# Moving the set-up of two weight matrices inside a four-layer graph network kernel

**Profile.** One profiled execution on the slowest core, in us unless ns is written; L12 is line 12 of the kernel. 1 busy time (PEld: TensorE's weight loads), 2 busy tenths in 40 slices (PEclk: granted clock), 3 DMA queues, 4 the chain that ended last, 5 costly groups with the idle time before them and its releaser, 6 DMA issues.

```text
span 2770.2 us, 58709 instructions
## 1 busy us (share of the span) xinstructions
PE 2700.3 (97%) x20992; PEld 2477.8 (89%) x20992; DVE 2348.8 (85%) x8054; ACT 2336.0 (84%) x6156; POOL 1047.3 (38%) x1298
## 2 busy tenths in 40 slices
PE   4899999999999999999999999999999999999988
PEld 4799999999999999999999999999999999999986
DVE  6688888888888888888888888888888888888876
ACT  3688888888888888888888888888888888888876
POOL 2333433433433433433433433433433433433433
PEclk8999999999999999999999999999999999999999
DMA  3000000000000000000000000000000000000000
GB/s 118 1 9 9 16 17 9 16 17 9 16 17 9 17 17 9 17 17 9 16 17 9 17 16 9 16 15 10 17 11 14 16 9 17 16 9 13 9 5 16
DMA packets 24594, 43.34 MB, mean 16 GB/s; under 512 B 3696, under 2 KB 6512, under 8 KB 24304
## 3 DMA queue, kind: packets, MB, share of 16 engines
q1 hardware_dynamic: 24304, 39.60, 4.3%
HBM read 22.81 MB, written 16.78 MB: 14 GB/s over the span
## 4 chain that ended last, share of the span: by engine, by line
PE 94%; DVE 3%; ACT 2%; POOL 1%; issue 0%; DMA 0%; POOLq 0%; SPq 0%; DVEq 0%
PE banks L904 18%; PE banks L898 18%; PE banks L899 17%; PE banks L891 16%; PE banks L916 13%; PE banks L1133 4%; PE banks L1114 4%; PE banks L979 2%; PE banks L1144 1%; PE banks L999 1%; DVE probs_t L657 0%; DVE probs L766 0%; ACT probs L570 0%; DMA probs_t<-in_L_gnn_a_dram 0%; DVE probs L810 0%
## 5 line engine op out<-in xcount | busy, mean ns | idle before, releaser
L916 PE MATMUL banks<-ident,probs 128*128 128x128 f32 x3072 | 450.6, 277 | 28.6 <-DVE probs L766 15.8
L916 PEld LDWEIGHTS banks<-ident,probs 128*128 128x128 f32 x3072 | 351.5, 141 | 61.2 <-DVE probs L766 24.5
L465 POOL TENSOR_TENSOR var_eps<-mean_var,eps 128x2 f32<-128x2 f32 x256 | 61.1, 239 | 864.8 <-DVE mean_var L754 864.8
L891 PE MATMUL banks<-h_buf,probs_t 128*128 128x256 f32 x1536 | 377.3, 382 | 1.0 <-ACT probs_t L576 0.8
L483 POOL TENSOR_TENSOR hid_low<-hid_t,hid_high 128x512 fp32r<-128x512 f32 x128 | 165.4, 1292 | 448.1 <-ACT hid_high L546 448.1
L891 PEld LDWEIGHTS banks<-h_buf,probs_t 128*128 128x128 f32 x1536 | 273.6, 191 | 29.9 <-ACT probs_t L576 2.0
L898 PE MATMUL banks<-w_full_high,hid_high 128*128 128x258 f32 (+1 forms) x1024 | 268.7, 295 | 7.8 <-DVE w_full_low L664 7.6
L570 ACT ACTIVATE probs<-probs,shift 128x256 f32<-128x256 f32 x512 | 256.8, 509 | 10.2 <-DVE probs L801 2.4
L899 PE MATMUL banks<-w_full_low,hid_high 128*128 128x258 f32 (+1 forms) x1024 | 257.3, 283 | 0.0
L625 ACT ACTIVATE probs<-probs,top 128x256 f32<-128x256 f32 x512 | 254.3, 501 | 1.7 <-DVE top L851 1.7
L801 DVE SCALAR_TENSOR_TENSOR probs<-probs 128x256 f32<-128x256 f32 x512 | 197.7, 418 | 25.0 <-ACT probs L564 19.9
(11 more groups left out here) (170 smaller groups left out, 9366.1 us busy)
## 6 DMA issues: line engine op xcount, KB each, us to landing
out_dram<-y_out SPq DMA_DIRECT2D x64, 256.0 KB, 2.1
x_even<-in_x_dram SPq DMA_DIRECT2D x32, 256.0 KB, 2.8
x_odd<-in_x_dram SPq DMA_DIRECT2D x32, 256.0 KB, 2.7
probs_t<-in_L_gnn_mlp_w_dram SPq DMA_DIRECT2D x2, 512.0 KB, 7.3
probs<-in_L_gnn_W_fc_dram SPq DMA_DIRECT2D x1, 1024.0 KB, 8.8
y_out<-in_L_gnn_W_dram SPq DMA_DIRECT2D x2, 256.0 KB, 5.4
probs_t<-in_L_gnn_a_dram SPq DMA_DIRECT2D x2, 256.0 KB, 6.9
hid_t<-in_L_gnn_a_fc_dram SPq DMA_DIRECT2D x1, 512.0 KB, 8.9
```

What stands on the lines that cost most here:

```text
L891: mm = pe.matmul(out, a, b, start=(k == 0), stop=(k == len(lhs) - 1))
L916: tr = pe.transpose(bank[:, b * 2 * P + a * P:b * 2 * P + (a + 1) * P], src[:, a, b * P:(b + 1) * P], ident[:, :])
```

**Timings so far.**

| | before |
|---|---|
| median of 3 runs | 2772.68 us |
| the profiled execution | 2772.29 us |
| its span | 2770.2 us |
| TensorE matmuls busy | 2700.3 us (97%) |
| VectorE busy | 2348.8 us (85%) |
| ScalarE busy | 2336.0 us (84%) |
| GpSimd busy | 1047.3 us (38%) |
| TensorE busy in 30 to 40 / 40 to 50 / 50 to 60 us | 7.07 / 2.62 / 7.98 us |
| granted TensorE clock in these | 0.53 / 0.67 / 0.77 |

**Reference program.**

```python
# layer 0 (slope 0.01, relu at the end); layer 2 is like it (slope 0.2, elu)
h = jnp.matmul(inp, W)
e_src = jnp.einsum('bnf,f->bn', h, a[:256, 0])
e_dst = jnp.einsum('bnf,f->bn', h, a[256:, 0])
e = leaky_relu(e_src[:, :, None] + e_dst[:, None, :])
attention = softmax(where(adj == 0, NEG_INF, e)); h_prime = attention @ h
# layer 1
out = relu(x @ mlp1_w + mlp1_b); residual = out
out = elu(_gat(out, None, W_fc, a_fc)) + residual
out = relu(out @ mlp2_w + mlp2_b); residual = out
out = relu(elu(_gat(out, adj, W_hand, a_hand)) + residual)
# the network; layer 3: q, k, v, 4 heads, masked softmax, Wo, layer norm
x = x + layer(maximum(_layernorm(x), 0.0))      # four times
```

**Patch.** Four pieces of set-up stand at other places, and the dictionary's keys now name the sample too. The operations themselves are the same.

- GpSimd: W_fc's remainders follow those of W0 and mlp1_w, ahead of the first sample's layer-1 rstd. They stood ahead of its hid_low.
- ScalarE: W_fc's rounding stands ahead of the first sample's layer-0 turn_probs. It stood behind it, ahead of the layer-1 turn.
- VectorE: W0's folds stand ahead of the first norm_low, and the six mask operations, which stood ahead of these folds, stand ahead of the first spread.
- VectorE: W_fc's folds stand ahead of the second sample's layer-0 norm_low, right behind its normalise. They stood behind that norm_low, ahead of the first sample's hid_low.

```diff
--- before.py
+++ after.py
@@ -406,8 +406,8 @@
             assert set(steps) == {step for _, step, i in timetable(engine)}, engine
             left = dict(setup)
             for first, step, i in order(engine, SAMPLES):
-                if first == 0 and (step, i) in left:
-                    left.pop((step, i))()
+                if (first, step, i) in left:
+                    left.pop((first, step, i))()
                 n = first + 1
                 steps[step](i, first % LANES, n, n - LANES if n > LANES else None)
             assert not left, left
@@ -507,8 +507,7 @@
             run(POOL, {"rstd": rstd_, "hid_low": hid_low_, "finish": finish, "finish_full": finish_full,
                        "down_low": down_low_, "beta": beta_,
                        "out": out},
-                {("rstd", 1): remainders("first", "up"), ("hid_low", 0): remainders("full"),
-                 ("finish_full", 0): remainders("down", "gats"), ("rstd", 2): remainders("heads")})
+                {(0, "rstd", 1): remainders("first", "up", "full"), (0, "finish_full", 0): remainders("down", "gats"), (0, "rstd", 2): remainders("heads")})
 
         @block.scalar
         def _(act):
@@ -644,8 +643,9 @@
                         "exps": exps, "turn_probs": turn_probs, "mix": mix, "mix_full": mix_full, "rows": rows_,
                         "down": down, "qk": qk, "scores": scores, "turn_heads": turn_heads, "spread_inv": spread_inv,
                         "turn_inv": turn_inv},
-                {("turn", 0): rounding("first"), ("project", 0): rounding("up"), ("turn", 1): rounding("full"), ("rows", 0): rounding("down", "gats"),
-                 ("mix_full", 0): rounding("heads")})
+                {(0, "turn", 0): rounding("first"), (0, "project", 0): rounding("up"),
+                 (0, "turn_probs", 0): rounding("full"), (0, "rows", 0): rounding("down", "gats"),
+                 (0, "mix_full", 0): rounding("heads")})
 
         @block.vector
         def _(dve):
@@ -685,16 +685,18 @@
                 dve.wait_ge(*all_of("gats"))
                 fold_gats(1, 2)
 
-            def masks_and_folds():
+            def fold_first():
                 dve.wait_ge(*all_of("first"))
+                fold_gats(0)
+                assert folds[0] == FOLDS["first"]
+
+            def make_masks():
                 by_tile = setup_adj.rearrange("p t (q u) -> p t u q", u=T)
                 for t in range(T):
                     for mask, test, value in ((mask_zero, ALU.is_equal, MASKED), (mask_neg, ALU.is_le, MASKED),
                                               (mask_far, ALU.is_equal, -MASKED)):
                         dve.tensor_scalar(mask[:, t, :].rearrange("p (u q) -> p u q", u=T), by_tile[:, t], 0.0, value,
                                           test, ALU.mult).then_inc(s_masks, 1)
-                fold_gats(0)
-                assert folds[0] == FOLDS["first"]
 
             def norm_low_(l, s, n, before):
 
@@ -879,7 +881,8 @@
                       "qk_low": qk_low, "hid_low": hid_low_, "down_low": down_low_, "rows_low": rows_low, "probs_low": probs_low_,
                       "values": values, "scores": scores, "head_inv": head_inv_, "mix_heads": mix_heads,
                       "out_project": out_project},
-                {("norm_low", 0): masks_and_folds, ("hid_low", 0): fold_full, ("finish_full", 0): fold_rest})
+                {(0, "norm_low", 0): fold_first, (0, "spread", 0): make_masks, (1, "norm_low", 0): fold_full,
+                 (0, "finish_full", 0): fold_rest})
 
         @block.tensor
         def _(pe):
```

**Predicted.** TensorE is busy 97% of the run but waits early for the first sample's chain; the W_fc product starting 7.2 us earlier, with up to 1 us lost and perhaps regained later, gave 2765.6 us, range 2761 to 2770.5.

**Effect.** Change in run time: -0.30%.

The changed kernel takes 2764.72 us (median of 8 runs, 2762.87 to 2766.85) against 2773.09 us for the kernel before (8 runs): 8.4 us less, a ratio of 0.9970 with a 95% interval of 0.9961 to 0.9978. The forecast was 2765.6 us.

A forecast was written before the change was run, and what follows sets the result against it.

The forecast's parts named there:

- VectorE stands still while GpSimd runs a remainder: First 100 us: the second sample's scaling took 4.49 us because GpSimd's 4.16 us remainder of W_fc began at 32.48.
- the forecast's case for the other side: W_fc remainder at 23 to 28 holds x's update and next scaling factor; projection behind folds costs second sample: 2773.7 us.
- W0's folds gain 0.7 us, ScalarE's earlier rounding gives back 0.2: W0's folds before the masks meet both first GpSimd remainders, gaining only about 0.7 us; W_fc's earlier rounding returns 0.2.
- The scaling ends near 32.7, the folds near 40.1, norm_low near 40.8, the W_fc product starts near 43.3: Chain to the first sample's W_fc product: folds end near 40.1 instead of 50.3, the product starts 7.2 us earlier.
- Remainders of w_down and the GATs then cost up to 1 us, a busier TensorE may return as much: At the row stages these GpSimd remainders may cost up to 1 us; TensorE idling less may return as much.
- What is won there carries to the end: After the W_fc product nothing is tied to a fixed moment, so time won there should carry to the end.
- The largest wait is the one before the W_fc product, 7.58 us: TensorE's largest wait in the first 100 us: 7.58 us, ended by W_fc's last fold on VectorE, product at 50.57.

**Why the prediction was right.**

The main cause of the 8.4 us is that VectorE no longer stands still under GpSimd's subtractions on the way to the first sample's product with W_fc, for which TensorE waited 7.58 us. Added up over the second sample's scaling and the folds, as each duration less that of the same operation undisturbed (0.73 for the scaling, 0.69 for a fold, 0.17 for the small cast):

| kernel | VectorE held, us | W_fc product after first projection, us | gain on the kernel before, us |
|---|---|---|---|
| before | 3.76 + 4.81 = 8.57 | 35.69 | 0 |
| changed | 0.94 | 28.31 | 8.4 |
| changed, GpSimd's W_fc remainder back | 3.75 + 1.11 = 4.86 | 32.78 | 3.3 |
| changed, W_fc's folds back | 4.97 | 33.93 | 3.5 |
| the same, later remainders moved away | 1.11 | 30.08 | 6.6 |

7.63 us less of standstill, and a first projection that starts 0.99 us earlier, are 8.62 us; the W_fc product starts 8.37 us earlier. Putting back either of the two large pieces brings back about 4 us of standstill and takes some 5 of the 8.4 us, each kernel measured against the kernel before that was run beside it; against the changed kernel's own median, taken in another group of runs, it takes 3.8 and 3.6 us.

That the sum comes out so close is in part luck. With the folds back in their old place and hardly any standstill (last row) the product comes 35.69 - 30.08 = 5.61 us sooner after the first projection than before the change, for 7.46 us less of standstill: some 1.8 us were hidden, since VectorE, once the scaling is free, waits 3.19 us for the second sample's rounded input where it had waited 1.52. The folds' new place fills that wait and wins about the same 1.8 us. So the change has two parts: the standstill taken away, and a wait filled with folds.

Point by point:

- *VectorE stands still while GpSimd runs a remainder.* Right in the cases forecast. The scaling fell from 4.49 to 0.73 us when the 4.16 us remainder was moved to 22.22, and returned to 4.48 us with it. The forecast was wider than what the trace shows: VectorE's update of x at 24.73, one operand of which lies in PSUM, took its usual 0.42 us in the middle of that remainder. That is also why the forecast's case for the other side, in which the early remainder holds the update of x, did not come. The Trainium skill, page "SBUF — State Buffer", section "Who interferes with whom", says that an operation of VectorE in a two-port mode, or with two inputs in SBUF, and one of GpSimd that reads SBUF exclude each other for the whole instruction, and that with at most one SBUF input outside those modes VectorE goes free. The trace agrees on the folds, which read two tensors in SBUF and were held (up to 2.86 us instead of 0.69), and on the update of x, which reads one and took 0.42 us. The scaling reads one tensor and was held; in which mode it ran the trace does not show.
- *W0's folds gain 0.7 us, ScalarE's earlier rounding gives back 0.2.* The first projection started at 13.89 instead of 14.88, 0.99 us, and ScalarE's step took 1.21 us from the turn's start to its own (20.78 to 21.99) where it took 1.15: 0.06 us, not 0.2. With the masks put back ahead of W0's folds the projection and the W_fc product were 0.85 and 0.88 us later, but the effect on the whole time was not resolved.
- *The scaling ends near 32.7, the folds near 40.1, norm_low near 40.8, the W_fc product starts near 43.3.* Measured: 32.40, 39.50, 40.09 and 42.20. This is the term that was mis-sized, 8.37 us instead of 7.2. About half of the 1.1 us was there by the end of the folds; of the rest most lies on TensorE, which took 2.05 us from its wait to the W_fc product against 2.5 forecast. The granted clock (last but two of the columns below) was 0.95 in the first 1.1 us of this, near the level of 2.4 GHz, and its matmuls took 0.28 us; before the change they took 0.41 to 0.42 us up to 40.7 us, at a granted clock of 0.50, that is 1.2 GHz. The half microsecond won on TensorE is luck of the execution: in three other kernels with the same steps in this stretch (the remainder put back, the folds doubled, the later remainders moved) it took 2.78 us at 0.50 each time, and with the masks put back 1.92 us at 1.00. The first line is of the changed kernel, the second of the one before; both are stretches of the view of busy time by window (TensorE, its weight loads, VectorE, ScalarE, GpSimd):

```profile
40.10:41.20 1.10, 1.05 (x8) 1.05 (x9) 0.00 (x0) 0.39 (x1) 0.00 (x0) 0.95 0.00 0
```

```profile
37.60:40.70 3.10, 3.10 (x16) 3.10 (x15) 2.08 (x2) 1.26 (x3) 1.28 (x1) 0.50 0.01 3
```

- *Remainders of w_down and the GATs then cost up to 1 us, a busier TensorE may return as much.* They held two small operations for 2.06 and 1.11 us instead of 0.16 each, and TensorE waited 1.22 us for it at the third row product. In all 1.3 of the 8.37 us were gone by the w_down product. What the clock may have returned by then is inside this and was not more.
- *What is won there carries to the end.* Right for the change as a whole, and only about right for its pieces: 7.08 us at the first w_down product, 7.91 at the second sample's, 7.04 at the last matmuls. With GpSimd's W_fc remainder back, 4.56 us of delay at the W_fc product came out as 2.3 us of span; doubled folds, 6.02 us of delay, as 4.8; with the later remainders moved, 1.26 us at the w_down product as 2.4. Single executions so differ by 1 us and more behind the front, and no run here shows why.
- *The largest wait is the one before the W_fc product, 7.58 us.* Not quite: the first projection waited 7.75 us. Nothing in the sum rests on it.

What the forecast did not price by itself is the folds' new place. Its sum rightly let the folds run free of the remainders of w_down and the GATs, but did not say what held them in the old place, and before the runs the place alone was expected to be worth 1.6 us. With the folds alone back behind norm_low the kernel took 2768.34 us, 4.9 us of the gain gone (3.6 us against the changed kernel's own median), because ScalarE then rounds w_down and the GATs' weights early and GpSimd subtracts them under the folds. With these remainders kept away as well it took 2766.49 us. So the new place works in the main by holding them back, and by about 1.8 us through the wait that it fills.

**What to carry to other kernels.**

An engine off the critical path can be the one that sets it: look for rows of the same operation whose durations differ by whole microseconds, and for what GpSimd ran just then. Put long GpSimd operations where VectorE waits anyway or works from PSUM, and when a step moves, ask which GpSimd operation it sets off and what that meets; moving the later remainders won 1.15 us at the row stages and lost 1.74 behind them, in part to a new standstill. Where a filled pipeline keeps TensorE busy throughout, most of what is won at its start is kept to the end: here 7.0 of the 8.4 us that the W_fc product gained.

**What was not expected of the hardware.**

Size does not matter to being held: an operation of VectorE on 4 elements in each partition took 2.26 us at 11.38 because a GpSimd operation had begun at 11.28. Which comes first is settled by tenths of a microsecond, and changes from execution to execution. With W_fc's folds put back, in its profiled execution, the same small operation ran at 11.08 in 0.16 us, GpSimd's began at 11.46, and the first projection started at 11.49 instead of 13.89; there the first mask took the delay, off the critical path:

```profile
11.08 0.16 DVE L664 TENSOR_TENSOR w_gat_low<-gat_a,w_gat_high 128x4 fp32r<-128x4 f32 x1
...
11.76 2.25 DVE L698 TENSOR_SCALAR mask_zero<-probs 128x256 f32<-128x256 int32 x1
...
11.46 2.40 POOL L456 TENSOR_TENSOR w_up_low<-probs_t,w_up_high 128x1024 fp32r<-128x1024 f32 x1 [1.37 <-ACT w_up_high L526]
```

This may be part of why the runs of the changed kernel spread over 4.0 us and those of the kernel before over 3.0 us; no run here shows it.
